# Split fp32r passes in place of an fp32 matmul in a forward transform

**Profiler page.** How to read it: one execution, slowest core, us unless ns; L and a number is a source line. 1 busy time by engine, 2 the same in 40 slices (tenths; PEclk the granted TensorE clock), 3 DMA queues, 4 the chain that set the end, 5 groups by cost and what they waited for, 6 DMA issues and landing times.

```text
span 528.2 us, 10386 instructions
## 1 busy us (share of the span) xinstructions
PE 481.6 (91%) x3708; PEld 441.3 (84%) x3708; DVE 379.3 (72%) x447; ACT 316.1 (60%) x570; POOL 353.6 (67%) x262
## 2 busy tenths in 40 slices
PE   0889799985999999999999999999999999999943
PEld 0766356342999999999999999999999999998943
DVE  5736865821999426887788887888888888652895
ACT  6653323234846458877666677777766667776514
POOL 2012787720446745888888888888888888785830
PEclk9999989987799999999999999999999999999967
DMA  8324601111000346666566666665666687830724
GB/s 268 124 77 134 251 3 41 40 40 40 1 1 2 101 110 218 231 201 203 194 204 229 235 233 234 233 221 199 199 199 207 212 230 241 263 121 24 238 79 159
DMA packets 53998, 82.38 MB, mean 156 GB/s; under 512 B 3653, under 2 KB 44174, under 8 KB 53846
## 3 DMA queue, kind: packets, MB, share of 16 engines
q1 hardware_dynamic: 48320, 67.98, 39.4%
q0 software_dynamic: 4416, 12.06, 7.0%
q10 hardware_dynamic: 1238, 2.01, 1.0%
HBM read 71.42 MB, written 10.22 MB: 155 GB/s over the span
## 4 chain that ended last, share of the span: by engine, by line
PE 64%; DVE 7%; DMA 2%; issue 1%; ACT 1%; SPq 0%; POOL 0%; DVEq 0%; POOLq 0%
PE psum L1062 31%; PE psum L1075 30%; DVE acc L1331 2%; PE psum L1088 2%; DMA raw<-ys_d 1%; DVE stats L1317 1%; DMA ys_d<-y,place_now 1%; PE psum L1106 1%; DVE w_lo L1217 0%; SPq L828 0%; ACT acc L1039 0%; DVE x_lo L1157 0%; DVE mv L1321 0%; PE psum L1116 0%; DVE both L1233 0%
## 5 line engine op out<-in xcount | busy, mean ns | idle before, releaser
L1075 PE MATMUL psum<-w_hi,h_hi 128*128 128x256 f32 x496 | 143.6, 289 | 7.7 <-DVE h_lo L1162 7.1
L848 POOL TENSOR_TENSOR h_lo<-scratch,h_hi 128x512 fp32r<-128x512 f32 x76 | 109.7, 1462 | 59.4 <-ACT h_hi L968 41.1
L1075 PE MATMUL psum<-w_lo,h_hi 128*128 128x256 f32 x496 | 141.4, 285 | 0.0
L1075 PE MATMUL psum<-w_hi,h_lo 128*128 128x256 f32 x496 | 141.3, 285 | 0.0
L1148 DVE TENSOR_TENSOR w_lo<-raw,w_hi 128x2048 fp32r<-128x2048 f32 x24 | 95.7, 3987 | 42.6 <-ACT w_hi L937 42.6
L854 POOL DMA_INDIRECT ys_d<-y,place_now x46 | 111.6, 2426 | 17.8 <-issue 10.3
L963 ACT ACTIVATE scratch<-psum,b_now 128x256 f32<-128x256 f32 x184 | 74.5, 474 | 70.9 <-PE psum L1062 68.3
L1062 PE MATMUL psum<-x_hi,w_hi 128*128 128x256 f32 x496 | 101.5, 286 | 3.6 <-DVE w_lo L1217 3.0
L1075 PEld LDWEIGHTS psum<-w_hi,h_hi 128*128 128x128 f32 x496 | 96.3, 194 | 8.0 <-issue 8.0
L1062 PE MATMUL psum<-x_lo,w_hi 128*128 128x256 f32 x496 | 100.8, 285 | 0.0
L1062 PE MATMUL psum<-x_hi,w_lo 128*128 128x256 f32 x496 | 100.8, 285 | 0.0
(11 more groups left out here) (176 smaller groups left out, 650.0 us busy)
## 6 DMA issues: line engine op xcount, KB each, us to landing
raw<-in_W_dram SPq DMA_DIRECT2D x50, 1024.0 KB, 5.9
image<-in_x_dram SPq DMA_DIRECT2D x8, 768.0 KB, 5.8
raw<-ys_d SPq DMA_DIRECT2D x14, 256.0 KB, 4.1
rows_d<-hrow SPq DMA_DIRECT2D x4, 512.0 KB, 2.9
b_rows<-in_b_dram ACTq DMA_DIRECT2D x1, 1152.0 KB
out_dram<-acc SPq DMA_DIRECT2D x1, 1024.0 KB, 4.2
ys_d<-y,place_now POOLq DMA_INDIRECT x46
xs<-rows_d,source_now POOLq DMA_INDIRECT x38, 4.2
```

Source lines behind the costliest of these rows:

```text
L848: pool.tensor_tensor(h1_lo[:, par, 2 * j:2 * j + 2, :], h1[:, 2 * j:2 * j + 2, :], h1_hi[:, par, 2 * j:2 * j + 2, :].bitcast(F32), ALU.sub ...
L1075: mm = pe.matmul(RB[:, 0:M] if last and j else G2[par][:, j * M:(j + 1) * M], h[:, par, ic, j * P:(j + 1) * P], w[:, wpar, ic, :], start=( ...
```

**Old kernel.**

| What | Before |
|---|---|
| median time of 3 runs | 527.55 us (527.41 to 530.28) |
| the profiled execution's own time | 530.24 us |
| its span | 528.2 us |
| PE busy | 481.6 us (91%) |
| DVE busy | 379.3 us (72%) |
| ACT busy | 316.1 us (60%) |
| POOL busy | 353.6 us (67%) |
| forward transform of the images (L450), PE busy | 14.5 us |

**Reference program.**

```python
h = _L0_tok_ref(x, L0_tok_scharr)                 # gray image, two 3x3 filters, |.|, sum / 2
h = _layernorm(h + _L0_attn_ref(h, ...), axis=-1)  # irfft(rfft(u) * rfft(K)) + u * D
h = _layernorm(h + _L0_ffn_ref(h, ...), axis=-1)   # top 2 of 8 experts and a shared one
```

**Patch.**

`h` is split: ScalarE copies it to an fp32r tile (`h_hi`), VectorE subtracts that from `h` and rounds the rest (`h_lo`). The two tables are split once in the same way. Each fp32 matmul of `spectra` becomes three fp32r matmuls: high with high, high with low, low with high. `h` keeps two pairs instead of four. GpSimd waits for `h_lo` before it writes a piece of `h` again; ScalarE waits for `spectra` of the pair before.

```diff
-        h = sb("h", [P, LH, PAIRS, W2])
+        h = sb("h", [P, 2, LH, W2])
+        h_split = sb("h_split", [P, LH, 2, W2], F32R)
+        dft_split = sb("dft_split", [P, 2, 2, P], F32R)
...
+                if g >= 2:
+                    pool.wait_ge(s_hsl, n - 3)
...
+            def h_hi(n):
+                g, lh = n // 2, n % 2
+                act.wait_ge(s_h, n + 1)
+                if g:
+                    act.wait_ge(s_u, n - 1)
+                act.activation(h_split[:, lh, 0, :], h[:, g % 2, lh, :], ACT.Copy).then_inc(s_hsh, 1)
...
+            act.wait_ge(s_late, 48)
+            act.activation(dft_split[:, :, 0, :], dft[:, 0:2, :], ACT.Copy).then_inc(s_dfth, 1)
             gray_first(4)
+            h_hi(1)
...
+            h_hi(3)
             gray_first(6)
...
             abs_edges(7)
+            h_hi(7)
             act.wait_ge(s_early, 96)
             deviation(1)
...
                 for j in range(2):
-                    pe.wait_ge(s_h, 2 * g + j + 1)
+                    if g == 0:
+                        pe.wait_ge(s_dftl, 1)
+                    pe.wait_ge(s_hsl, 2 * g + j + 1)
...
                     for ri in range(2):
-                        mm = pe.matmul(SPECTRA[:, 2 * j + ri, :], dft[:, ri, :], h[:, j, g, :], start=True, stop=True)
+                        for n, (d, x) in enumerate(((0, 0), (0, 1), (1, 0))):
+                            mm = pe.matmul(SPECTRA[:, 2 * j + ri, :], dft_split[:, ri, d, :], h_split[:, j, x, :],
+                                           start=(n == 0), stop=(n == 2))
...
+            def h_lo(n):
+                g, lh = n // 2, n % 2
+                dve.wait_ge(s_hsh, n + 1)
+                dve.tensor_tensor(h_split[:, lh, 1, :], h[:, g % 2, lh, :], h_split[:, lh, 0, :].bitcast(F32),
+                                  ALU.subtract).then_inc(s_hsl, 1)
...
+            h_lo(0)
             gray_rest(5)
+            dve.wait_ge(s_dfth, 1)
+            dve.tensor_tensor(dft_split[:, :, 1, :], dft[:, 0:2, :], dft_split[:, :, 0, :].bitcast(F32), ALU.subtract
+                              ).then_inc(s_dftl, 1)
+            h_lo(1)
...
             products(0)
+            h_lo(3)
             gray_rest(6)
...
             moments(1)
+            h_lo(7)
             scale(1)
             products(3)
```

More of the change, by code:

```diff
@@ L163, in front @@
         s_abs, s_h = sem("s_abs"), sem("s_h")
+        s_hsh, s_hsl = sem("s_hsh"), sem("s_hsl")
+        s_dfth, s_dftl = sem("s_dfth"), sem("s_dftl")
         s_exp0, s_dta, s_far = sem("s_exp0"), sem("s_dta"), sem("s_far")
@@ L251, in sum_filters @@
                 pool.wait_ge(s_abs, 2 * n + 2)
-                pool.tensor_tensor(h[:, lh, g, :], half_abs[:, lh, 0, :], half_abs[:, lh, 1, :],
+                if g >= 2:
+                    pool.wait_ge(s_hsl, n - 3)
+                pool.tensor_tensor(h[:, g % 2, lh, :], half_abs[:, lh, 0, :], half_abs[:, lh, 1, :],
                                    ALU.add).then_inc(s_h, 1)
@@ L369, in _ @@
             gray_hi(3)
+            h_hi(0)
             abs_edges(1)
+            act.wait_ge(s_late, 48)
+            act.activation(dft_split[:, :, 0, :], dft[:, 0:2, :], ACT.Copy).then_inc(s_dfth, 1)
             gray_first(4)
+            h_hi(1)
             abs_edges(2)
@@ L375, in _ @@
             gray_hi(5)
+            h_hi(2)
             for k in range(2):
@@ L392, in _ @@
             abs_edges(4)
+            h_hi(4)
             abs_edges(5)
+            h_hi(5)
             act.wait_ge(s_pad, 3)
@@ L398, in _ @@
             copy_xt(0)
+            h_hi(6)
             abs_edges(7)
+            h_hi(7)
             act.wait_ge(s_early, 96)
@@ L649, in scale @@
                                          ).then_inc(s_shift, 1)
+            h_lo(0)
             gray_rest(5)
+            dve.wait_ge(s_dfth, 1)
+            dve.tensor_tensor(dft_split[:, :, 1, :], dft[:, 0:2, :], dft_split[:, :, 0, :].bitcast(F32), ALU.subtract
+                              ).then_inc(s_dftl, 1)
+            h_lo(1)
             gray_lo(4)
             gray_lo(5)
+            h_lo(2)
             dve.wait_ge(s_kfc, 4)
             products(0)
+            h_lo(3)
             gray_rest(6)
@@ L660, in _ @@
             products(1)
+            h_lo(4)
             moments(0)
+            h_lo(5)
             scale(0)
             products(2)
+            h_lo(6)
             moments(1)
+            h_lo(7)
             scale(1)
```

**Predicted.** No engine was taken to limit the front throughout; the chain from the last piece of h to the router sets its end. Delays net of savings made 2 us on 527.55; predicted 529.3 us, range 526.0 to 532.3.

**After the run.** The kernel now needs 0.88% more time.

The changed kernel took 533.62 us (median of 4 executions, 532.76 to 534.92) against 528.31 us for the kernel before (527.41 to 530.28). The ratio is 1.0088 with a 95% interval of 1.0063 to 1.0112, so by the ratio it is slower by about 4.6 us; the two medians lie 5.3 us apart.

A forecast was written before the change was run, and what follows sets the result against it.

The forecast's parts named there:

- What the passes give back: Forward transform on TensorE: twelve passes take 2.95 us against 3.70, giving back 0.75 us a pair, 3.0 in all.
- An earlier end of the second pair: Behind the second pair TensorE waits 3.36 us for ScalarE anyway, so ending earlier there only lengthens that wait.
- The middle: Third piece's copy and subtraction stand ahead of the last gray images and delay the filters by about 0.7 us.
- The end: Last pair: copy, subtraction and variance steps add 1.4 us; with earlier delay, products start near 98.3 us, 2.1 later.
- The sum: Whole kernel: products 2.1 us later, the rest of the front following, make 2 us on 527.55.
- TensorE's clock: Front: longer gaps drop the clock earlier; two or three more slow groups add 3 to 5 us, about 533.5 us.

**Why the prediction was wrong.**

The forecast was 529.3 us, slower by 2 us and within 1% (its sum, 2 us on 527.55, makes 529.55). The measured ratio of 1.0088 stays within 1%, but the time, 533.62 us, lies above the range of 526.0 to 532.3.

**The main cause.** The change is slower because sixteen copies and subtractions, and the split of the tables, went into the in-order lists of ScalarE and VectorE ahead of work that sets the front's end, and TensorE then waits for what they make. With all the splits done and the old fp32 matmul kept, the kernel took 531.31 us, 0.77% above before (0.48 to 1.06). With the passes kept and the splits left out it took 528.98 us, 0.13% above (0.00 to 0.27). The splits make the loss, and the passes do not pay for it. GpSimd's new wait, for the subtraction before it writes a piece again, ended none of its idle times in the trace of the changed kernel. Behind the front nothing changed: from the first matmul behind the choice of experts to the end, all eight traces take 386.6 to 387.8 us.

**What the passes give back: 0.75 us a pair, 3.0 in all.** Too much. In the second pair twelve passes took 3.06 us where fp32 took 3.70, so 0.64. The Trainium skill, page "FP8 and Floating Point Precision", section "TensorE Precision Notes", counts true FP32 as four passes through the array, which makes three passes three quarters, an estimate; the traces have 3.06 / 3.70 = 0.83, and they decide. In the third and fourth pair the passes come in two halves of six, and these took about 1.95 and 1.66 us, together as long as the 3.60 of fp32. Over all four pairs TensorE's busy time in this transform fell from 14.5 to 13.3 us, so by 1.2.

**An earlier end of the second pair only lengthens TensorE's wait.** Right in part, and not what happened in the changed kernel. All times here count from the start of the filter sums near 22 us, which makes traces comparable. With the passes alone the transform of that pair ended 1.1 us earlier than before (40.45 against 41.59 us), and 0.7 us of that went into the wait, 4.04 us in place of 3.36; the 18 filter matmuls behind it took 7.03 us at a granted clock of 0.51. In the changed kernel the wait grew to 4.77 us, yet the transform ended no earlier (41.67): the filters behind it came 1.5 us later. In a trace of before with the 3.36 us wait these matmuls took 4.54 us, in another 6.03.

**The middle: 0.7 us of delay before the last pair.** This is the step that failed, a term of the sum sized too small: 1.8 us stood in its place. They are read where the filters of the last pair's first piece end (64.70 us in the changed kernel, 62.86 before). The term counted only the copy and subtraction of piece 3. For the lists alone that was right: with all the splits done and the old matmul kept, the same point came at 63.52 us, 0.7 late. What was left out is that the engines wait for each other over the new operands. The first products already started 2.1 us late (51.44 - 22.37 = 29.07 us against 48.14 - 21.13 = 27.01). TensorE waited 1.12 us for the low part of the tables and, in the third pair, 0.74 us for a subtraction. ScalarE waited 1.49 us for TensorE before it could copy piece 2, with the copies of the filter's spectrum behind. With these and pieces 3 and 7 moved in the lists, the first products came at 49.16 - 22.09 = 27.07 us, as before. That run also brought the last products 2.4 us forward, but in its trace the new place of the last subtraction cost 2.8 us behind them, and the kernel took 533.13 us.

**The end: 1.4 us more for the last pair.** Right. From the same point to the last products are 13.67 us in place of 12.19, so 1.5 more, and 12.18 with the last pair left in fp32. That kernel's time, 532.98 us, shows no clear gain; 1.5 us are 0.28%, less than the intervals can tell.

**The sum: 2 us.** Between two traces whose filter matmuls behind the long wait took equally long, 6.03 and 6.02 us, the last products and the third transposition came 3.3 us later: 2.1 from the splits by themselves, and 1.2 more once the passes wait for them, net of what the passes save. The measured 4.6 us hold 1.3 us more.

**The rest stays open; TensorE's clock, which the prediction named as its risk, is likely.** The last back transform did not get slower, as feared: it took 3.70 us against 5.40 in both traces of before. So the 533.5 us that the prediction put on that risk come close to the measured time by luck. But the mean granted clock over the span was 0.966 in the changed kernel's four executions and 0.974 in thirteen executions of before. Every kernel with a part of the change showed a lower mean clock than the executions of before that were timed with it. The splits also leave less to win from a good clock. In before, the third transposition came at 85.54 us where the filter matmuls behind the long wait took 4.54 us, and at 87.09 where they took 6.03. In the changed kernel VectorE idled only 0.44 us for the back transform behind these matmuls, before 1.66, since a subtraction stands there. With these matmuls at full speed in both kernels the third transposition would therefore be some 4.5 us later in place of 3.3, an estimate from these numbers (90.40 less 0.44 against 85.5). Which matmuls ran at 1.2 GHz in the timed executions was not recorded, so this part is argued, not shown.

**What to carry to other kernels.**

A cheaper matmul pays only where TensorE is what the next step waits for, and the operands that it needs must be made by engines with room at that very place in their lists. Before adding a small instruction to an in-order list, look at what stands behind it and at what it waits for: a copy of 0.63 us with a 1.49 us wait in front moved a whole stage. Test the parts of such a change apart, the new operands with the old matmul and the new matmul with free operands, since two such runs name the side that costs.

**What the runs showed of the hardware.**

A VectorE instruction with both inputs in SBUF waits for a GpSimd add that is under way. The subtraction took 0.68 us when GpSimd was idle and 1.44 when it began inside an add, and an instruction over 4 columns took 0.16 us elsewhere and 2.07 beside a 2.34 us add, ending when that add ended. The Trainium skill, page "SBUF — State Buffer", section "Who interferes with whom", says that a VectorE instruction with two SBUF inputs contends with a GpSimd instruction that reads SBUF; these runs agree.

The same filter matmuls of the same kernel took 5.88 us in one execution and 7.14 in another at the start, and 6.03 and 4.54 behind a wait of 3.36 us, so two traces of one kernel differ by 1.3 and 1.5 us at these places, as much as one part of the change costs. The Trainium skill, page "TensorE: Matmul & The Clock Gate", section "What's actually happening", says that the number of slow matmuls at the start varies from run to run of one kernel; the 5.88 and 7.14 us agree.
